# Attention plus feed-forward block: query and key projections contracted over 64 rows, issued as pairs behind unit 5

**Profile.** The page is one execution under the profiler, slowest core; times in us unless marked ns, Lnnn a source line. Parts: engine busy times, 40 slices in busy tenths (PEclk is TensorE's granted clock), DMA queues, the critical chain, the costliest instruction groups (busy, mean ns, idle before and its releaser), DMA issues.

```text
span 1514.5 us, 36031 instructions
## 1 busy us (share of the span) xinstructions
PE 1479.1 (98%) x11802; PEld 909.9 (60%) x11802; DVE 1175.8 (78%) x5070; ACT 1041.6 (69%) x2081; POOL 694.1 (46%) x1485
## 2 busy tenths in 40 slices
PE   6999999999999999999999999999999999999995
PEld 3556666666666666666666666666666666665653
DVE  4887787887787887787887787887787887787771
ACT  2576777776777776777776777776777776777763
POOL 2343444453445453445453445454445454445332
PEclk9899999999999999999999999999999999999997
DMA  6343334343334343334343334343334343333220
GB/s 158 88 114 99 104 103 119 90 124 99 103 104 118 90 125 100 101 106 120 87 127 100 100 107 118 88 127 99 100 107 117 90 127 99 100 107 102 76 72 28
DMA packets 171327, 156.78 MB, mean 104 GB/s; under 512 B 21831, under 2 KB 171143, under 8 KB 171143
## 3 DMA queue, kind: packets, MB, share of 16 engines
q1 hardware_dynamic: 171142, 154.50, 36.1%
HBM read 35.32 MB, written 16.78 MB: 34 GB/s over the span
## 4 chain that ended last, share of the span: by engine, by line
PE 91%; ACT 3%; issue 2%; DVE 2%; POOL 1%; DMA 1%; POOLq 0%; DVEq 0%; ACTq 0%
PE pv_ps L821 19%; PE s_ps L804 18%; PE st_ps L791 17%; PE pv_ps L723 7%; PE pv_ps L770 7%; PE st_ps L786 7%; PE sh_ps L742 4%; PE sh_ps L753 4%; PE sh_ps L746 4%; PE sh_ps L738 2%; ACT yT L507 1%; ACT xn2T L466 1%; PE sh_ps L759 1%; PE sh_ps L749 1%; DVE scrap L597 1%
## 5 line engine op out<-in xcount | busy, mean ns | idle before, releaser
L597 DVE CUSTOM_DVE_ANT_0 scrap<-s_ps,causal 128x512 bf16<-128x512 f32 (+3 forms) x2048 | 896.1, 485 | 253.2 <-PE s_ps L804 249.6
L502 ACT ACTIVATE probs<-st_ps 128x512 f32<-128x512 f32 x1280 | 695.1, 601 | 141.9 <-PE st_ps L791 140.8
L804 PE MATMUL s_ps<-ks,qs 96*128 96x512 bf16 (+3 forms) x2048 | 467.0, 302 | 3.0 <-DMA ks<-kpart 1.3
L791 PE MATMUL st_ps<-qs,ks 99*128 99x512 bf16 (+3 forms) x2048 | 443.4, 299 | 0.0
L786 PE MATMUL st_ps<-after,ident_b 128*128 128x256 bf16 (+1 forms) x1280 | 322.1, 252 | 1.5 <-DMA qs<-nmT 0.6
L821 PE MATMUL pv_ps<-probs,vv 128*32 128x512 f32 (+3 forms) x4096 | 302.2, 435 | 1.6 <-ACT probs L502 1.3
L791 PEld LDWEIGHTS st_ps<-qs,ks 99*128 99x128 bf16 x2048 | 200.9, 98 | 118.1 <-issue 31.3
L804 PEld LDWEIGHTS s_ps<-ks,qs 96*128 96x128 bf16 x2048 | 183.7, 98 | 141.7 <-issue 78.9
L428 POOL TENSOR_TENSOR x<-x,yb 128x256 f32<-128x256 f32 x128 | 93.3, 729 | 352.8 <-DVE yb L610 352.8
L821 PEld LDWEIGHTS pv_ps<-probs,vv 128*32 128x32 f32 x4096 | 125.8, 109 | 199.8 <-issue 164.3
L507 ACT ACTIVATE yT<-pv_ps 128x512 f32<-128x512 f32 x128 | 76.6, 598 | 199.9 <-PE pv_ps L821 199.9
(11 more groups left out here) (103 smaller groups left out, 1559.5 us busy)
## 6 DMA issues: line engine op xcount, KB each, us to landing
qs<-qpart SPq DMA_DIRECT2D x384, 128.0 KB, 2.4
ks<-kpart SPq DMA_DIRECT2D x384, 128.0 KB, 2.4
xin<-x SPq DMA_DIRECT2D x32, 512.0 KB, 3.6
x<-x SPq DMA_DIRECT2D x32, 512.0 KB, 4.0
out<-xo SPq DMA_DIRECT2D x64, 256.0 KB, 2.3
qs<-nmT SPq DMA_DIRECT2D x128, 12.0 KB
wa<-w_a SPq DMA_DIRECT2D x2, 256.0 KB, 3.5
woT<-w_oT SPq DMA_DIRECT2D x1, 256.0 KB, 3.4
```

The source lines that it names most:

```text
L502: nc.scalar.activation(probs[p_slot(par, s, 0, u)][:, b, :], st_ps[:, v % DEEP, :], ACT.Exp, scale=SCALE).then_inc(exp_ok, 1)
L597: last = nc.vector.tensor_tensor_reduce(scrap[:, (n * UNITS + i) % DEEP, at:at + w], s_ps[:, (n * UNITS + i) % DEEP, at:at + w], causal[:, ...
L791: last = mm(to[:, at:at + T - P * j], ks[par][0:K_ST, h, P * j:P * (j + 1)], qs[par][0:K_ST, h, P * j:], start=False, stop=True, skip_grou ...
L804: last = mm(s_ps[:, (n * UNITS + i) % DEEP, at:at + P * (j + 1)], qs[to][0:ROWS, h, P * j:P * (j + 1)], ks[to][0:ROWS, h, 0:P * (j + 1)], ...
```

**Old kernel.**

- median of 3 runs: 1515.19 us (1514.07 to 1515.91)
- profiled execution, its own time: 1516.09 us
- its span: 1514.5 us
- mean granted TensorE clock: 0.989
- TensorE busy: 1479.1 us (98%)
- VectorE busy: 1175.8 us (78%)
- ScalarE busy: 1041.6 us (69%)
- GpSimd busy: 694.1 us (46%)
- TensorE share of the chain of waits that ended last: 91%
- of it, the projections (line 723): 7%

**Computes.**

```python
k_eff = (W_dq.T @ W_uq.T @ W_uk).reshape(nh, hs, kvl)         # kvl = 64 latent rows
v_eff = (W_uv.T @ W_o.T).reshape(kvl, nh, hs).transpose(1, 0, 2)
c_kv = x @ W_dkv.T
q = (x @ W_dq.T @ W_uq.T).reshape(B, T, nh, hs).transpose(0, 2, 1, 3)
q_lat = jnp.einsum('bhtd,hdl->bhtl', q, k_eff)
attn = jnp.einsum('bhtl,bsl->bhts', q_lat, c_kv) / math.sqrt(hs)
attn = softmax(where(causal, attn, -inf))
ctx = jnp.einsum('bhts,bsl->bhtl', attn, c_kv)
y = jnp.einsum('bhtl,hld->bhtd', ctx, v_eff)                   # x = x + y
h = ((layernorm(x) @ weight) @ aux_weight1) @ aux_weight2      # x = x + tanh(h + bias)
```

**Patch.** The four projections of a batch become two pairs, one in step 0 and one in step 1, both behind unit 5. In a pair the keys come first and contract over rows 64 to 127; the queries contract over rows 0 to 63. The queries still go to `pv_ps`. The keys of all batches but the first take the next bank of the scores' ring, which shifts the bank numbers of the units behind them. Unit 8 of such a step takes the keys' bank again and waits for their remainder. ScalarE makes both high parts together after pair 2 and both middle parts together after pair 4; VectorE makes the remainders after units 6 and 7.

```diff
-HEADS = ((0, 2, 1, "p0"), (0, 4, 0, "p1"), (1, 2, 1, "p2"), (1, 4, 0, "p3"), (2, 2, 1, "f0"), (3, 2, 1, "f1"))
+HEADS = ((0, 2, 1, "p0"), (1, 2, 1, "p2"), (2, 2, 1, "f0"), (3, 2, 1, "f1"))
...
+        def ring(n, i):
+            keys = min(max(n - 2, 0) // NQ, NB - 1) * 2
+            if 2 <= n < 2 + NQ * (NB - 1):
+                keys += min((n - 2) % NQ, 2) + (1 if (n - 2) % NQ < 2 and i > 5 else 0)
+            return n * UNITS + i + keys
+
+        def ring_keys(b, g):
+            return ring(4 * (b - 1) + g + 2, 5) + 1
+
+        ring_users = {ring(n, i): (n, i) for n in range(STEPS) for i in range(UNITS)}
+
+        def ring_wait(pe, place):
+            before = place - DEEP
+            if before in ring_users:
+                n, i = ring_users[before]
+                pe.wait_ge(s_read, n * UNITS + (i + 1))
+            elif before >= 0:
+                b, g = next((b, g) for b in range(1, NB) for g in range(2) if ring_keys(b, g) == before)
+                pe.wait_ge(rest_ok, 4 * b + (2 * g + 1))
...
         def heads_bank(b, p):
             if known(b) and b == 0:
                 return (st_ps[:, 0, :], st_ps[:, 1, :], st_ps[:, 2, :], s_ps[:, 1, :])[p]
+            if p % 2 == 0:
+                return s_ps[:, ring_keys(b, p // 2) % DEEP, :]
             return pv_ps[:]
...
-                    if a and s in (1, 2) and u == 1:
-                        mid(k + 1, 2 * s - 1)
                     if a and s < 2 and u == 4:
                         mid(k + 1, 2 * s)
+                        mid(k + 1, 2 * s + 1)
...
                             if name[0] == "p":
                                 high(k + 1, int(name[1]))
+                                high(k + 1, int(name[1]) + 1)
...
-                    if a and s in (1, 2) and i == 0:
-                        remainder(k + 1, 2 * s - 1)
-                    if a and s < 2 and i == 5:
+                    if a and s < 2 and i == 6:
                         remainder(k + 1, 2 * s)
+                    if a and s < 2 and i == 7:
+                        remainder(k + 1, 2 * s + 1)
...
             def project(b, p, down):
                 pe.wait_ge(emptied, down)
-                w, g = (wq, wk)[p % 2], p // 2
-                mm(heads_bank(b, p), w[:, P * g:P * (g + 1)], downT[:], start=True, stop=True)\
+                w, g, rows = (wk, wq)[p % 2], p // 2, (slice(L, P), slice(0, L))[p % 2]
+                mm(heads_bank(b, p), w[rows, P * g:P * (g + 1)], downT[rows, :], start=True, stop=True)\
                     .then_inc(head_full, 1)
...
-                wait(pe, s_read, n * UNITS + (i - (DEEP - 1)))
+                ring_wait(pe, ring(n, i))
...
                                 pe.wait_ge(rest_ok, 4 * (k + 1) + p)
+                                ring_wait(pe, ring_keys(k + 1, p // 2))
                                 project(k + 1, p, fill_no(k, 0, "A down") + 1)
+                                project(k + 1, p + 1, fill_no(k, 0, "A down") + 1)
```

More of the change, by code:

```diff
@@ L290, in stack_parts @@
                 for p in range(3):
-                    for which, stack, rows in ((0, qs, Q_PART), (1, ks, K_PART)):
-                        sp.wait_ge((hi_ok, mid_ok, low_ok)[p], b * 4 + (2 * g + which + 1))
+                    for which, stack, rows in ((1, ks, K_PART), (0, qs, Q_PART)):
+                        sp.wait_ge((hi_ok, mid_ok, low_ok)[p], b * 4 + (2 * g + 2 - which))
                         for r in range(PARTS):
@@ L355, in prelude @@
             def prelude():
-                for t in (wk, wv, wq, ident, ident_b, causal, after, nm):
+                for t in (wv, ident, ident_b, causal, after, nm):
                     nc.gpsimd.memset(t[:], 0.0)
@@ L400, in low @@
             def low(b, p):
-                which, g = p % 2, p // 2
+                which, g = 1 - p % 2, p // 2
                 pool.wait_ge(mid_ok, b * 4 + (p + 1))
@@ L597, in unit @@
                     last = nc.vector.tensor_tensor_reduce(
-                        scrap[:, (n * UNITS + i) % DEEP, at:at + w], s_ps[:, (n * UNITS + i) % DEEP, at:at + w], causal[:, T - w:T], 1.0, MASKED,
+                        scrap[:, ring(n, i) % DEEP, at:at + w], s_ps[:, ring(n, i) % DEEP, at:at + w], causal[:, T - w:T], 1.0, MASKED,
                         ALU.add, ALU.max, mx[:, q, NT * hh + j:NT * hh + j + 1])
@@ L800, in scores @@
                     pe.wait_ge(stacked[q // 2], b * STACK + STACK)
-                wait(pe, s_read, n * UNITS + (i - (DEEP - 1)))
+                ring_wait(pe, ring(n, i))
                 for hh, j, at in unit_parts(i):
                     h = HQ * q + hh
-                    last = mm(s_ps[:, (n * UNITS + i) % DEEP, at:at + P * (j + 1)], qs[to][0:ROWS, h, P * j:P * (j + 1)],
+                    last = mm(s_ps[:, ring(n, i) % DEEP, at:at + P * (j + 1)], qs[to][0:ROWS, h, P * j:P * (j + 1)],
                               ks[to][0:ROWS, h, 0:P * (j + 1)], start=True, stop=True)
```

**Predicted.** The prediction took TensorE, busy 1479.1 of 1514.5 us, to bound the kernel. From 1515 us it took off 54 us saved by pairs and added 13 us of new waits, giving 1474 us, range 1459 to 1503.

**Effect.** Change in run time: +0.48%.

The changed kernel takes 1522.05 us (1521.89 to 1525.43, 4 runs) beside 1515.54 us for the kernel before (1514.07 to 1515.91, 4 runs): a ratio of 1.0048, 95% interval 1.0034 to 1.0061. It is slower by 6.5 us, under 0.5%: clear of the noise, but under the 2% from which a change is called slower here.

What follows compares the result with a forecast made beforehand.

Steps and rivals of the forecast that it cites:

- TensorE sets the end, so what the projections take on it counts in full.: Whole kernel: TensorE is busy 1479.1 of 1514.5 us with next to no mid-kernel idle time, so projection time counts fully.
- The halves work at the same time.: Projection pairs on TensorE: two row halves overlap and run about twice as fast, judged from four column parts at 3.6 times.
- A pair saves 0.87 us, 54 us in all.: The 62 projection pairs outside the prelude: each takes about 0.9 us on TensorE instead of 1.77 us.
- New waits of 0.2 us a pair, 13 us in all: Behind each pair: the keys' held bank, the queries' earlier remainder, full VectorE and ScalarE's order give back an estimated 13 us.
- The other side: the halves do not overlap, 1528 us.: Rival at the pairs: each still costs 1.77 us and new 0.2 us waits stay, giving 1528 us; chance of slower 0.07.

**Why the prediction was wrong.**

The forecast was 1474 us, at least 1459 and at most 1503; the kernel takes 1522.05 us, slower than the 1515.54 us before.

- **TensorE sets the end, so what the projections take on it counts in full.** It held for the length of the pair: with the same pairs over 128 rows the kernel takes 1566.6 us instead of 1522.0. But it was taken from averages, TensorE 98% busy and VectorE 78%. In the steps with projections VectorE was close behind it (a step's scores are ten units of one bank each, all read by VectorE): before the change it was busy for 9.51 of 9.85 us from the first score that it reads behind the first projection (unit 6 of step 0) to the end of the reads before the next step's first remainder. From unit 6 to unit 6 of the next step it was busy for 10.12 of 10.83 us. Saving 0.70 us there asked for a VectorE that is never idle.
- **The halves work at the same time.** Right. The Trainium skill, TensorEngine Tiling (Array Packing), section Key Properties, says that tiles operate independently and in parallel; this trace agrees, both halves start within 0.01 us of each other in each pass. Two halves were expected to run about twice as fast because four column quarters ran 3.6 times as fast; they ran 1.67 times as fast (1.07 us instead of 1.79).
- **A pair saves 0.87 us, 54 us in all.** Too large by a fifth. The pair takes 1.07 us and not 0.9, which saves 0.70 us a pair; measured on the whole kernel, 44.6 us. The two passes start 0.53 us apart, where full-height ones start 0.43 us apart. Why was not isolated.
- **New waits of 0.2 us a pair, 13 us in all** (62 x 0.2 is 12.4). This is the step that failed. I named the right places (the keys' bank until the remainder, the queries' remainder in front of unit 8, VectorE full there) and gave them a size without adding up VectorE's queue. The stretch with the first pair went from 10.83 to 10.97 us though the pair saves 0.70 us, so 0.84 us were added; the second went from 11.34 to 11.70 us, so 1.06 us were added. Over 31 batches that is 59 us, four to five times 13. All but 0.09 us of the first 0.84 are waits for reads by VectorE, seen one by one in the timeline (0.32, 0.22 and 0.20 us). A later step gave 0.24 us a batch back, because ScalarE's middle part no longer delays a transpose there. The sum, -0.70 - 0.70 + 0.84 + 1.06 - 0.24 = +0.26 us a batch or 8 us, is near the 6.5 us measured; it is the two traces' step lengths over again, so it says where the time went and proves no cause.
- **The other side: the halves do not overlap, 1528 us.** It is near the measured time by luck: the kernel became slower with halves that do overlap.

The main cause of the measured outcome is VectorE's time behind each pair. It reads the scores' ring, makes both remainders and normalises in one queue, and from unit 6 of step 0 to beyond the next pair it is busy for 10.07 of 10.11 us. Its work from unit 6 to the next step's unit 6 hardly moved (10.12 us before, 10.07 after), and the step is that work plus the gap in which it waits for unit 6 behind the pair: 10.97 us with halves and a gap of about 0.9, 11.67 us with the same pair over 128 rows and a gap of 1.6. With both remainders cut from 512 to 64 columns and nothing else changed the kernel took 1481.3 us instead of 1522.05; with the queries' remainder alone cut, 1503.55 us. So lending the keys a bank of the ring does not cost this by itself, since they still took it; a short keys' remainder also gives it back earlier, and the runs do not separate that from the shorter queue.

Why the change is slower than nothing at all, and not merely no faster: before it, VectorE made the first remainder in the gap between unit 5 and unit 6, starting it before the next scores were ready, and was idle there for only 0.44 us. The change put the keys' remainder behind unit 6, VectorE is idle for 0.93 us in that gap, and unit 8 waits until the keys' bank is free. With that one remainder moved back in front of unit 6 the kernel took 1506.4 us, 0.6% faster than before the change. That is still 30 us short of the forecast. The places of the queries' remainder and of ScalarE's middle part of the queries matter little: with both of them back where the kernel before had them as well, it was 1508.5 us, and by the times in the trace the outputs then wait for that remainder; with only the middle part moved it was 1522.3 us.

What stays open: the kernel before was not run with short remainders, so what they cost there is not measured; its TensorE counts as busy for 10.83 of 10.83 us in that step, which leaves little to gain. Nor is it known why TensorE starts a pair 0.09 us late and why its passes are 0.53 us apart. Whether more ring banks would hide VectorE's backlog was not tried (all eight banks are in use), and neither was giving the remainders to another engine.

**What to carry to other kernels.**

When the engine at 98% loses work in one stage, add up the next engine's queue in that same stage, between two points where it is idle; if it has only some tenths of a microsecond to spare there (0.71 of 10.83 us here), that is about all that can be gained, however low its average is, and any new order has to fill its idle time as well as the old one did. When two producers are drawn together, put a read that is ready into the gap that the merged product leaves for the reader. Moving a read within a full in-order queue helps where it fills idle time (15.6 us here, for the keys' remainder); moving the queries' remainder only moved the wait, from a ring bank to the outputs' bank. Taking work out of the queue gave most, 40.7 us.

**What the runs showed of the hardware.**

- Two 64-row f32 products of 512 columns on the two row halves, into two banks, take 1.07 us as a pair, against 1.79 us for the same two over 128 rows back to back: a factor of 1.67. The Trainium skill, TensorEngine Tiling (Array Packing), section Theoretical Speedup, gives up to 2 for this size; the measurement stays below.
- The queries' first pass starts 0.01 us behind the keys' first pass, although the keys' product stands whole in front of it in the program.
- The list of TensorE's own waits hides short ones: unit 8 started about 0.3 us late in both steps with a pair, 62 times, for the keys' remainder, but the products show 2.5 us in 16 waits for it, while the weight loads show 26.7 us in 62.
